# A new time table for a software-pipelined encoder, and the placement transfers of the rounded parts of Q and K issued by ScalarE

### What is the reference?

```python
h = batch_norm(relu(windows(x) @ W.T + b))                 # 5 frames to a window
h = h + gelu_attention(ln(h), keys, values)                # 1024 key and value tokens
h = h + lora_experts(ln(h))                                # top 2 of 8, rank 16
q, k, v = heads(ln(h) @ Wq.T), heads(ln(h) @ Wk.T), heads(ln(h) @ Wv.T)          # set 0
h = h + softmax(q @ k.T / 16) @ v
n = ln(h); p = softmax(mean(n) @ rw + rb)
for m in range(2):                                                               # sets 1 and 2
    q, k, v = (heads(n @ w[m] + b[m]) for w, b in ((wq, bq), (wk, bk), (wv, bv)))
    x = x + p[m] * (softmax(q @ k.T / 4) @ v @ wo[m] + bo[m])
h = h + x + top2_of_8_experts(ln(x))                       # 256 -> 512 -> 256, gelu
```

### What does the change do?

`PERIOD` goes from 1250 to 1204, every time in `PLAN` is another one, and `FRONT` deals the banks in another way. The transfers of the rounded parts, two of the three slots of a table for each of Q and K (8 transfers for a set), are issued by ScalarE right behind the instruction that writes them. Those of the remainders (4 for a set) stay with SyncE. The number and size of the transfers and all products are as before.

```diff
-PERIOD = 1250
+PERIOD = 1204
 PLAN = """
...
-    n3@2652 hik.0@2660 k.0@2665 hiq.0@2667 q.0@2699 lok.0@2709 place_k.0@2728 loq.0@2737 score.0.0@2894
...
-    v.2.0@3724 place_q.1@3725 score.1.11@3729 place_q.2@3732 score.1.12@3737 score_out.1.5@3752 score.1.13@3753
...
+    rows_token.3@2450 n3@2455 n3_out@2458 lok.0@2472 hik.0@2501 k.0@2508 hiq.0@2522 loq.0@2522 q.0@2563 v.0.0@2668
+    score.0.0@2683 score.0.1@2683 score.0.2@2685 v.0.1@2686 score.0.3@2687 score.0.4@2688 score.0.5@2706
...
+    attend.2.11@4004 weigh_out.1.1@4004 max_columns_out.2@4011 attend_out.1.12@4015 attend_out.1.13@4017
+    attend_out.1.14@4018 attend_out.1.15@4019 context_out.1.1@4027 place_max.2@4048 attend.2.12@4050
...
-FRONT = {"a2", "a3", "av", "c01", "c10", "c20", "c21", "cT1", "conv", "ffn", "gz", "h01", "h10", "k0", "lg0", "lg1",
-         "mx1", "n1T", "n4T", "n5T", "o03", "o10", "o20", "o22", "o23", "q0", "q2", "rc", "sp", "v0", "v1",
-         "wo1", "y0"}
+FRONT = {"a2", "a3", "av", "c00", "cT0", "cT1", "conv", "h00", "h10", "k0", "k1", "k2", "lg0", "lg1", "mx0", "mx2",
+         "o03", "o11", "o20", "o21", "o23", "rc", "sp", "v0", "v1", "v2", "wo0", "y0", "y1"}
...
+        def place_parts(eng, c, st, w, slots):
+
+            i = table_of((c, st))
+            table = {"q": qT, "k": kT}[w][i]
+            parts = {"q": (hi["q"], hi["q"], lo["q"]), "k": (hi["k"], lo["k"], hi["k"])}[w]
+            for s in slots:
+                for j in range(2):
+                    eng.dma_start(table[HW * j + s:HW * j + s + CORE:SLOTS, :, :].bitcast(F32),
+                                  parts[s][:, j, :].bitcast(F32)).then_inc(placed[w][i], 16)
...
-                def place(c, st, w, table, parts):
-
-                    i = table_of((c, st))
-                    last = set_before(SETS_RUN, SET_N, (c, st), TABLES)
-                    if last is not None:
-                        sp.wait_ge(shifted_full, max(NTH["attend"][last + (h,)] for h in range(H)))
+                def place_low(c, st, w):
+                    before = set_before(SETS_RUN, SET_N, (c, st), TABLES)
+                    if before is not None:
+                        sp.wait_ge(shifted_full, max(NTH["attend"][before + (h,)] for h in range(H)))
                     wait_read(sp, c, f"{w}{st}")
-                    for j in range(2):
-                        for s, part in enumerate(parts):
-                            sp.dma_start(table[i][HW * j + s:HW * j + s + CORE:SLOTS, :, :].bitcast(F32),
-                                         part[:, j, :].bitcast(F32)).then_inc(placed[w][i], 16)
+                    place_parts(sp, c, st, w, {"q": (2,), "k": (1,)}[w])
...
                     ins.then_inc(hi_ready[w], 1)
+                    act.wait_ge(hi_ready[w], NTH["hi" + w][c, st])
+                    before = set_before(SETS_RUN, SET_N, (c, st), TABLES)
+                    if before is not None:
+                        act.wait_ge(shifted_full, max(NTH["attend"][before + (h,)] for h in range(H)))
+                    place_parts(act, c, st, w, {"q": (0, 1), "k": (0, 2)}[w])
```

More of the change, by code:

```diff
@@ new lines @@
+    x_load@0 x_columns_out@1108 x_columns@1189 conv.0@1209 conv.1@1243 batch_norm@1261 norm_token.1@1416
+    rows_token.1@1424 n1@1510 gram@1604 gram_out@1632 diagonals@1709 n1_out@1723 spread@1783 spread_out@1840
+    keys.0@1941 keys.1@1956 keys.2@1957 keys.3@1967 token_values.0.0@1974 token_values.0.1@2019
+    token_values.1.0@2035 token_values.1.1@2043 token_values_out@2061 keys_out.0@2075 keys_out.1@2076
+    norm_token.2@2081 n2@2090 keys_out.2@2099 keys_out.3@2100 n2_out@2143 rows_token.2@2189 route_out@2204
@@ new lines @@
+    route@2221 gates@2256 gap_exp@2309 ceg_columns_out@2313 ceg_columns@2329 ffn_out@2369 norm_token.3@2410 ffn@2411
+    rows_token.3@2450 n3@2455 n3_out@2458 lok.0@2472 hik.0@2501 k.0@2508 hiq.0@2522 loq.0@2522 q.0@2563 v.0.0@2668
+    score.0.0@2683 score.0.1@2683 score.0.2@2685 v.0.1@2686 score.0.3@2687 score.0.4@2688 score.0.5@2706
+    score.0.6@2707 score_out.0.0@2716 score_out.0.1@2716 score_out.0.2@2717 score_out.0.3@2722 score.0.7@2726
+    score.0.8@2736 score.0.9@2751 score.0.10@2752 score_out.0.4@2756 score_out.0.5@2757 score_out.0.6@2761
@@ new lines @@
+    score_out.0.7@2765 score_out.0.8@2766 place_k.0@2771 place_q.0@2775 score.0.11@2783 score.0.12@2796
+    score.0.13@2801 score.0.14@2805 score_out.0.9@2814 score_out.0.10@2814 score_out.0.11@2815 score_out.0.12@2817
+    score_out.0.13@2828 score_out.0.14@2831 score.0.15@2847 score_out.0.15@2849 v_out.0@2859 max_columns.0@2880
+    max_split.0@2886 attend.0.0@2924 attend.0.1@2925 attend.0.2@2944 attend.0.3@2945 max_columns_out.0@2964
+    attend.0.4@2980 attend.0.5@2981 attend_out.0.0@3001 attend_out.0.1@3001 attend_out.0.2@3004 attend_out.0.3@3021
@@ new lines @@
+    attend.0.6@3030 attend.0.7@3031 attend_out.0.4@3043 attend_out.0.5@3044 attend_out.0.6@3057 attend_out.0.7@3059
+    attend_out.0.8@3068 weigh.0.0@3080 attend.0.8@3081 attend.0.9@3081 attend.0.10@3081 attend.0.11@3082
+    weigh.0.1@3083 attend.0.12@3084 attend.0.13@3085 weigh.0.2@3091 context_out.0.0@3092 attend.0.14@3093
+    attend.0.15@3094 attend_out.0.9@3095 context_out.0.1@3095 place_max.0@3098 weigh.0.3@3104 weigh_out.0.0@3104
+    context.0.0@3113 attend_out.0.10@3117 attend_out.0.11@3118 context.0.1@3122 norm_mix.4@3133 weigh_out.0.1@3137
@@ new lines @@
+    attend_out.0.12@3138 attend_out.0.13@3147 attend_out.0.14@3156 attend_out.0.15@3186 rows_mix.4@3207
+    norm_mix.5@3212 weigh_out.0.2@3212 weigh_out.0.3@3214 n4@3219 rows_mix.5@3223 k.1@3228 lok.1@3248 q.1@3256
+    loq.1@3286 n4_out@3308 q.2@3315 hik.1@3324 hiq.1@3328 loq.2@3408 score_out.1.0@3415 lok.2@3419 k.2@3433
+    score.1.0@3434 place_k.1@3447 score_out.1.1@3448 hiq.2@3451 score.1.1@3460 score_out.1.2@3462 hik.2@3475
+    score.1.2@3478 score.1.3@3479 score_out.1.3@3495 score.1.4@3497 score.1.5@3498 score_out.1.4@3507
@@ new lines @@
+    score_out.1.5@3508 v_out.1@3516 mean0@3520 score_out.1.6@3538 score_out.1.7@3539 score.1.6@3546
+    score_out.1.8@3546 score.1.7@3547 score_out.1.9@3551 score_out.1.10@3554 v.1.0@3558 v.1.1@3559
+    score_out.1.11@3571 place_q.1@3577 logits_out0@3584 score_out.1.12@3585 score_out.1.13@3590 score.1.8@3594
+    score.1.9@3595 place_q.2@3603 logits.0@3606 score.1.10@3610 score.1.11@3614 score.1.12@3616 score.1.13@3616
+    score.1.14@3617 score.1.15@3618 score_out.1.14@3618 score_out.1.15@3630 max_split.1@3655 score.2.0@3656
@@ new lines @@
+    score.2.1@3657 max_columns.1@3660 logits_exp.0@3661 score_out.2.0@3664 score_out.2.1@3665 score_out.2.2@3666
+    score_out.2.3@3671 score_out.2.4@3687 score_out.2.5@3688 score_out.2.6@3692 score.2.2@3696 place_k.2@3703
+    max_columns_out.1@3704 score_out.2.7@3704 attend_out.1.0@3705 attend_out.1.1@3705 score_out.2.8@3709
+    score.2.3@3718 mix_weights@3719 score_out.2.9@3732 score_out.2.10@3734 score.2.4@3735 score_out.2.11@3748
+    score_out.2.12@3749 score.2.5@3776 attend.1.0@3777 attend.1.1@3782 score.2.6@3783 attend_out.1.2@3793
@@ new lines @@
+    attend_out.1.3@3795 attend_out.1.4@3796 score.2.7@3811 attend.1.2@3813 score.2.8@3814 attend.1.3@3815 v.2.0@3818
+    attend_out.1.5@3819 attend.1.4@3824 attend.1.5@3825 score.2.9@3825 score.2.10@3826 score_out.2.13@3830
+    v.2.1@3830 score_out.2.14@3831 score.2.11@3832 attend.1.6@3833 attend.1.7@3833 score.2.12@3834 weigh.1.0@3835
+    score.2.13@3836 attend.1.8@3837 attend.1.9@3837 score.2.14@3838 weigh.1.1@3838 attend.1.10@3841 attend.1.11@3842
+    score.2.15@3842 attend_out.1.6@3844 attend_out.1.7@3845 score_out.2.15@3846 max_split.2@3848 bias_rows@3873
@@ new lines @@
+    weigh.1.2@3873 max_columns.2@3877 attend.1.12@3885 attend.1.13@3886 context.1.0@3887 attend.1.14@3888
+    attend.1.15@3888 attend.2.0@3893 attend.2.1@3894 attend_out.1.8@3894 weigh.1.3@3895 attend.2.2@3909
+    attend.2.3@3912 place_max.1@3915 context_out.1.0@3923 attend.2.4@3931 attend.2.5@3933 attend_out.1.9@3936
+    context.1.1@3942 v_out.2@3946 attend_out.1.10@3952 attend.2.6@3954 attend.2.7@3957 weigh.2.0@3973
+    attend_out.1.11@3979 weigh_out.1.0@3981 attend.2.8@3986 attend.2.9@4001 weigh.2.1@4001 attend.2.10@4002
@@ new lines @@
+    attend.2.11@4004 weigh_out.1.1@4004 max_columns_out.2@4011 attend_out.1.12@4015 attend_out.1.13@4017
+    attend_out.1.14@4018 attend_out.1.15@4019 context_out.1.1@4027 place_max.2@4048 attend.2.12@4050
+    attend.2.13@4051 weigh_out.1.2@4054 attend_out.2.0@4056 attend_out.2.1@4057 attend_out.2.2@4057
+    attend_out.2.3@4057 weigh_out.1.3@4058 weigh.2.2@4082 cT.0@4083 attend.2.14@4090 attend.2.15@4091
+    context.2.0@4096 wo.0@4106 context_out.2.0@4112 weigh.2.3@4112 attend_out.2.4@4116 attend_out.2.5@4129
@@ new lines @@
+    attend_out.2.6@4130 attend_out.2.7@4138 attend_out.2.8@4138 attend_out.2.9@4139 attend_out.2.10@4140
+    context.2.1@4142 attend_out.2.11@4144 weigh_out.2.0@4145 attend_out.2.12@4150 wo_out.0@4153 attend_out.2.13@4160
```

(25 more changed lines are left out.)

### What does the profiler show before the change?

One profiled execution on the slowest core, in us unless ns is written; L12 is line 12 of the kernel. 1 busy time (PEld: TensorE's weight loads), 2 busy tenths in 40 slices (PEclk: granted clock), 3 DMA queues, 4 the chain that ended last, 5 costly groups with the idle time before them and its releaser, 6 DMA issues. The chain is left out here.

```text
span 3692.1 us, 62219 instructions
## 1 busy us (share of the span) xinstructions
PE 3470.5 (94%) x22896; PEld 2556.2 (69%) x22896; DVE 2191.4 (59%) x5467; ACT 1587.5 (43%) x3268; POOL 267.8 (7%) x459
## 2 busy tenths in 40 slices
PE   4799999999999999999999999999999999999986
PEld 3567777667777776777777677777767777667754
DVE  2366655566655666666566666566666655666542
ACT  0244344443344544444454434445444444443432
POOL 0000000000000000000000000000000000000000
PEclk8789999999999999999999999999999999899986
DMA  2223332223323323333332233233233322223330
GB/s 87 33 43 76 79 72 59 64 45 79 79 62 67 71 63 57 79 79 70 68 67 62 52 79 79 63 67 71 63 57 79 79 62 67 55 56 78 76 63 27
DMA packets 209859, 243.09 MB, mean 66 GB/s; under 512 B 23234, under 2 KB 191766, under 8 KB 209176
## 3 DMA queue, kind: packets, MB, share of 16 engines
q1 hardware_dynamic: 209560, 239.12, 30.1%
HBM read 78.94 MB, written 8.26 MB: 24 GB/s over the span
## 5 line engine op out<-in xcount | busy, mean ns | idle before, releaser
L1105 DVE TENSOR_REDUCE row_max<-score 126x2 f32<-126x504 f32 x1536 | 992.3, 679 | 303.9 <-PE score L687 297.9
L896 ACT ACTIVATE room<-prob 126x504 f32<-126x504 f32 x1536 | 848.4, 593 | 489.7 <-PE prob L711 468.6
L687 PE MATMUL score<-kT,qT 48*126 48x252 f32 x3072 | 614.8, 342 | 59.7 <-DVE row_max L1105 26.4
L711 PE MATMUL prob<-qT,kT 50*126 50x252 f32 x3072 | 604.5, 343 | 52.0 <-ACT room L896 33.4
L687 PEld LDWEIGHTS score<-kT,qT 48*126 48x126 f32 x3072 | 406.0, 202 | 244.8 <-DVE row_max L1105 154.9
L711 PEld LDWEIGHTS prob<-qT,kT 50*126 50x126 f32 x3072 | 387.4, 201 | 254.6 <-ACT room L896 151.8
L1091 DVE SCALAR_TENSOR_TENSOR k_lo<-back,qk_bias,k_hi 128x252 fp32r<-128x252 f32 x128 | 55.5, 475 | 383.1 <-ACT k_hi L865 198.7
L726 PE MATMUL back<-room,vaug 126*32 126x252 f32 x3584 | 274.0, 439 | 0.0
L616 PE MATMUL front<-values,gelT 128*126 128x256 f32 x1024 | 236.4, 379 | 0.0
L1227 POOL TENSOR_SCALAR var<-mv 126x2 f32<-126x2 f32 x192 | 53.9, 281 | 2322.8 <-DVE mv L945 2322.8
L616 PEld LDWEIGHTS front<-values,gelT 128*126 128x126 f32 x1024 | 190.1, 188 | 26.3
(11 more groups left out here) (185 smaller groups left out, 4941.5 us busy)
## 6 DMA issues: line engine op xcount, KB each, us to landing
experts<-in_fw SPq DMA_DIRECT2D x128, 512.0 KB, 4.8
kT<-k_hi SPq DMA_DIRECT2D x384, 126.0 KB, 3.7
qT<-q_hi SPq DMA_DIRECT2D x384, 126.0 KB, 3.8
kT<-k_lo SPq DMA_DIRECT2D x192, 126.0 KB, 3.8
qT<-q_lo SPq DMA_DIRECT2D x192, 126.0 KB, 4.0
out<-hf SPq DMA_DIRECT2D x32, 252.0 KB
xs<-in_x SPq DMA_DIRECT2D x32, 128.0 KB, 2.2
qT<-maxT SPq DMA_DIRECT2D x192, 15.8 KB
```

The source lines that it names most:

```text
L687: last = pe.matmul(score_bank[n % 2][0:TT, tt * TP:(tt + 1) * TP], qT[i][r:r + CORE, p, tt * TT:(tt + 1) * TT], kT[i][r:r + CORE, p, :], s ...
L711: last = pe.matmul(prob_bank[n % 2][0:TT, tt * TP:(tt + 1) * TP], kT[i][r:r + CORE + 2, p, tt * TT:(tt + 1) * TT], qT[i][r:r + CORE + 2, p ...
L896: act.activation(probs[:, n % RING, :, :], prob_bank[n % 2][0:TT, 0:2 * TP].rearrange("p (k t) -> p k t", k=2), ACT.Exp, scale=SCALE[st]). ...
L1105: dve.tensor_reduce(row_max[SET_N[c, st] % 2][:, :, h], score_bank[n % 2][0:TT, 0:2 * TP] .rearrange("p (t k) -> p t k", t=2), AX.X, ALU.m ...
```

### How fast was the old version?

| | before |
|---|---|
| median of 3 runs | 3724.54 us (3711.9 to 3744.91) |
| profiled execution | 3693.82 us, span 3692.1 us |
| mean granted TensorE clock | 0.937 |
| TensorE products busy | 3470.5 us (94%) |
| VectorE busy | 2191.4 us (59%) |
| ScalarE busy | 1587.5 us (43%) |
| DMA share | 30.1% |

### What was expected?

The prediction took TensorE to bound the kernel, its products busy 100.33 of 103 us in a steady stretch. It summed 3724 - 40 + 32 - 10 to about 3706 us, 8 times in 10 between 3630 and 3790 us.

### What happened to the run time?

The edit cost 3.6% of the run time.

The changed kernel is slower: 3857.4 us median (3843.71 to 3858.46), beside 3718.22 us for the kernel before in the same measurements, a ratio of 1.0357 with a 95% interval of 1.0292 to 1.0421. That is 139 us.

A forecast was written before the change was run, and what follows sets the result against it.

The forecast's parts named there:

- fuller tables: First scores of a set: tables full 2.4 us earlier behind a remainder, taking back 40 of 61 us of waits.
- the issues on ScalarE: ScalarE's queue: 768 issues at 603 ns hold it 463 us; charged 1 us a clip, 32 us in all.
- the order: TensorE's waits for the banks: the new order credited with 10 us, products and waits staying the same in kind.
- the open idle time: TensorE: 2.8 of a clip's 109.5 us idle, about 90 us over 32 clips; no order wins much more, 2.4%.
- its strongest case against itself: ScalarE's 2.4 us blocks mostly exposed, in set 0 and shared-bank releases: 3 us a clip, about 3780 us; slower by over 1%: 0.31.
- The wait for the issues of set 2: ScalarE, sets 1 and 2: four issues, 2.4 us without a new exponential, fall where few exponentials are due.
- In set 0 the hold falls among exponentials: ScalarE, set 0: the hold falls twice a clip among set 1's exponentials; other products fill in, 1 us a clip charged.
- 61 us of waits for the last remainder: First score of a set waits for Q's last remainder: 37.9 + 23.1 = 61 us, of which 40 were taken back.

### Why was the prediction wrong?

The prediction was 3706 us, a little faster, in a range of 3630 to 3790 us: 40 us less for fuller tables, 32 us more for the issues on ScalarE, 10 us less for the order. The kernel took 3857.4 us. That is the sum of two large effects of opposite sign, and the prediction sized both far too small: it charged 32 us for what the issues do to ScalarE (measured: 360 us) and credited the new order with 10 us (measured: 220 us).

**The main cause.** Issuing the rounded parts of Q and K from ScalarE holds that engine for 2.7 us on average behind each of six roundings a clip, and this costs 360 us: with the new order kept and all transfers issued by SyncE, the kernel took 3497.2 us instead of 3857.4. It is the hold and not the transfers: with SyncE issuing all of them, and eight small copies on ScalarE in the place of the four issues, 2.8 us long, the kernel took 3860.5 us; with five copies, 1.75 us long, 3683.7 us. TensorE's products then wait for VectorE's row maxima (112.2 us in all, against 20.8 with SyncE's issues) and for ScalarE's exponentials (85.8 against 17.2), which is 160 of the 168.5 us by which its idle time grew.

**What the order gains.** The prediction said that, with products busy 100.33 of 103 us, no order could win more than the open idle time, about 90 us or 2.4%. This step failed. The new order alone, with all transfers from SyncE as before, won 5.6% (ratio 0.9443, 0.9393 to 0.9493), 220 us. Of the 196.6 us between the profiled spans only 44 were idle time; 152 came out of busy time itself (3470.5 to 3318.3 us), with the same 22896 products. In four clips of the kernel before, the mean granted clock was 0.95, and in the new order without ScalarE's issues it was 1.00. For one clip, products are busy 106.8 of 109.5 us before and 101.4 of 103.3 us in that run: 5.4 us less of busy time, 0.8 us less of idle time. The row that the prediction read had the clock in it: 100.33 us of products at a clock of 0.92 would be some 92 us at full clock, an estimate of 8 us a clip that the sum left out. This is a place where the kernel before loses its clock, in a stretch of single scores and shifted scores:

```profile
2064.00:2068.00 4.00, 4.00 (x21) 3.03 (x20) 3.83 (x9) 2.53 (x5) 1.81 (x2) 1.00 0.04 12
2068.00:2072.00 4.00, 3.52 (x24) 2.25 (x23) 4.00 (x9) 3.04 (x7) 0.00 (x1) 0.97 0.36 95
2072.00:2076.00 4.00, 4.00 (x32) 2.12 (x36) 2.43 (x5) 1.65 (x4) 0.00 (x0) 0.50 0.84 133
```

Busy PE (first figure behind the length) is 4.00 of 4 us in the first stretch and in the third, and the third runs at half the clock. Weight loads (the second) fall from 3.03 to 2.12 us. A full PE row was read as an engine at its limit, and it is not. The Trainium skill says so (Perfetto Trace Analysis, Identifying the Most-Contended Engine): matmul busy time does not tell how close TensorE is to its peak, and the busy share of weight loads is one of the two measures to use instead. The trace agrees that there was room: that share was 69% in the kernel before, beside 94% for the products. But it is still 70% in the kernel that is 5.6% faster; what moved is the mean granted clock, from 0.937 to 0.975. Why the new order keeps the clock up stays open: its times, its period and its banks were only run together. A thin stretch alone doesn't bring the clock down: from 2016 to 2020 us the new order with SyncE's issues has weight loads busy 2.08 of 4 us and products 3.65, at a clock of 1.00.

**What the issues cost.** The prediction charged 32 us for 768 issues on ScalarE, 24 a clip in groups of four. It had the right price of an issue (603 ns foreseen, 622 measured) and the right danger, but charged 1 us a clip; its strongest case against itself had 3. Measured from clip to clip it is 114.9 - 103.3 = 11.6 us. This is the step that put the forecast on the wrong side: four issues in a row were taken for nearly free on an engine that is 43% busy. Three things were missed.

- The wait for the issues of set 2 was dismissed because few heads' exponentials are due there. But right behind the two roundings stands the exponential for the gates. VectorE needs it, makes the gates, and only then reads the scores, so TensorE stood 2.88 us in the one clip that was read in order of time. With ScalarE issuing for set 2 alone, in the new order, the kernel took 3666.4 us, 169 us over the 3497.2 us with no issue on ScalarE.
- In set 0 the hold falls among exponentials as said, and in the same clip TensorE stood 2.12 us, not 1, behind the rounding of Q. By subtraction this set has some 179 us. Set 1, where ScalarE's next work waits for TensorE anyway, cost 12 us when it alone was issued from there.
- A lower clock follows both of these stops. Between the new order with SyncE's issues and the changed kernel, idle time grew by 168.5 us (177.2 to 345.7) and busy time by 192.7 us (3318.3 to 3511.0) for the same products: more than half of the cost is in products that run slower. The clock was 1.00 before the stop of 2.88 us, 0.64 in the 4.7 us behind it, and 0.50 for 8 us behind the stop of 2.12 us.

**What the earlier tables gain.** The prediction took back 40 of 61 us of waits for the last remainder, since the tables fill sooner. The 61 us were too large: they add the waits of weight loads (37.9 us) and of products (23.1 us), which count the same stops twice. The longest of them, 12.9 and 12.5 us, ends for both rows at the start of the same score:

```profile
116.44 0.50 PEld L687 LDWEIGHTS score<-kT,qT 48*126 48x126 f32 x4 [12.94 <-DMA qT<-q_lo]
116.45 0.79 PE L687 MATMUL score<-kT,qT 48*126 48x252 f32 x4 [12.54 <-DMA qT<-q_lo]
```

So the products stood 23.1 us, over half of it in one stop in the first clip, and no more than that could come back. Their waits for transfers of Q are 10.4 us in the changed kernel, 11.5 us with the new order and all six transfers behind the remainder on SyncE, and 13.2 us with the old order and ScalarE's issues. Either half of the change takes 10 to 12 us of them away, and issuing early gave next to nothing on top of the new order. The Trainium skill (DMA: Bandwidth & Descriptors, Issuing engines are not separate DMA queues) says that issuing from several engines saves only the time on the sequencer, "which is usually small relative to the DMA itself". The trace agrees on the first point: transfers issued by ScalarE took 3.7 and 4.3 us to landing (medians for Q and K), the same ones from SyncE in the new order 3.2 and 3.1 us, so none landed faster there. On the second, an issue is 0.62 us of about 4 us to landing, and on ScalarE that time was the loss.

**Do the two add up?** By themselves the order gave -220 us and the issues in the old order +320 us (4036.6 against 3717.0), which makes 3817 us; 3857 was measured. So they nearly do: the 40 us between are not far from the noise, as the kernel before took 3680 to 3734 us in those measurements.

### What carries over to other kernels?

Before an engine is given the issuing of transfers, look at what stands behind it in its own queue, and follow that to the engine that sets the pace: four issues of 0.6 us are a 2.5 us instruction there, nearly free in one place (12 us for 256 issues) and ruinous in another (169 us for 256). Take the idle engine for it, even if the transfer starts later. And where the granted clock is below 1, a full row of matmuls still has room: the new order alone won 220 us, and less than a quarter of it was open idle time (44 of the 196.6 us between the profiled spans). And where two rows of TensorE wait for the same thing, count the stop once.

### What did the runs show of the hardware that was not expected?

- Issuing a transfer of 128 rows of 252 columns between tiles of SBUF takes its queue about 0.6 us, on ScalarE as on SyncE (622 and 603 ns median), and up to 2.05 us on ScalarE at worst; a 512 KB load of experts took 0.35 us to issue.
- A stop of TensorE of two to three microseconds was followed by a lower clock for longer than the stop: 2.12 us of waiting, then 8 us at 0.50; 2.88 us of waiting, then 4.7 us at 0.64 on average.
- The cost of a hold grew faster than its length here: 0, 1.75 and 2.82 us behind each rounding gave 3497.2, 3683.7 and 3860.5 us, which is 107 us of time per us of hold up to 1.75 us, and 165 us per us beyond it.
